# Last layer's weights loaded behind attention and quantised in the score block, x loaded in eight pieces, first choice of experts made in the score block

## The chip, the core and the metric

The kernel runs on one core of a Trainium2 chip. The core has TensorE (matrix products, with a separate load of its stationary operand), VectorE, ScalarE, GpSimd and SyncE, each with its own instruction queue; SyncE only issues transfers here. Sixteen DMA engines move data between the memory and the core. The metric is the time of one execution on the device in microseconds. In the program's names "bank" is one of the eight banks of PSUM, into which TensorE writes.

## What is computed

Two transformer layers over x (64 batches, 128 rows, 128 channels) with a context of 64 x 77 rows:

```python
x = x + _L0_xattn_ref(ctx_1024, ctx_1024, _layernorm(x, axis=-1), mask_Bx1xSxS2_ik1, L0_xattn_w_out, L0_xattn_b_out)
x = x + _L0_ffn_ref(_layernorm(x, axis=-1), L0_ffn_router_w, L0_ffn_correction_bias, L0_ffn_gate_w, L0_ffn_up_w, L0_ffn_down_w, L0_ffn_shared_gate_w, L0_ffn_shared_up_w, L0_ffn_shared_down_w)
x = x + _L1_xattn_ref(ctx_1024, _layernorm(x, axis=-1), L1_xattn_ln_m_g, L1_xattn_ln_m_b, L1_xattn_ln_l_g, L1_xattn_ln_l_b, L1_xattn_Wq, L1_xattn_Wkv, L1_xattn_Wout)
x = x + _L1_ffn_ref(_layernorm(x, axis=-1), L1_ffn_w_gate, L1_ffn_w_up, L1_ffn_w_down)
```

The first feed-forward part is a mixture of 16 experts in 4 groups. Its routing, per row: scores, the two best groups by the sum of their two best experts, the four best experts in them, weights that sum to one.

```python
scores = jax.nn.sigmoid(logits)
sb = scores + correction_bias
grp_top = jax.lax.top_k(sb.reshape(S, G, EPG), PER_GROUP_K)[0]
group_scores = grp_top.sum(axis=-1)
_, group_idx = jax.lax.top_k(group_scores, TOPK_GROUP)
...
_, topk_idx = jax.lax.top_k(masked, K)
w = w / (w.sum(axis=-1, keepdims=True) + 1e-20)
```

The last feed-forward part has its three weight matrices quantised to four bits in blocks of 32, and its activations in 16 bits:

```python
s = jnp.maximum(jnp.max(jnp.abs(wb), axis=-1, keepdims=True) / qmax, 1e-12)
wq = jnp.clip(jnp.round(wb / s), -qmax - 1.0, qmax) * s
```

## The kernel before

x stays in SBUF for the whole kernel, 64 batches of 128 rows on the 128 partitions. The program is a row of blocks, each ended by a barrier of all engines, so a block ends with its last engine:

- `load_first` (lines 217 to 326): SyncE issues x in four pieces of 16 batches (L247), and between the first and the second the three raw weight matrices of the last layer (L252, L253), 192 KB each; `w_out` of the first attention comes last (L257), and SyncE waits for it. VectorE takes row statistics of each batch (`statistics`, a loop of four a pass, L275), quantises the three matrices after the first piece (`quantise`, L280 to L286, seven instructions each, every one waiting for the one before), and after the low halves of two of them (L297) takes the statistics of the other three pieces. TensorE turns the quantised matrices (L306), ScalarE copies them (L321 to L325).
- `row_scales` (L329 on): mean and 1/root of all rows, on VectorE with one root on ScalarE; the first instruction is L358.
- `attention0`: 64 batches in a software pipeline. SyncE's order is written out by hand: the mask of four batches and four contexts a round (L465, L462), and in the rounds 1 to 6 two later weights ahead of the round's wait (L479). `prepare_weights` splits these later weights.
- `row_scales` again, then `ffn0`, which first calls `score_all` (L1079): groups of four batches; VectorE normalises the rows (`fr_xn`, L1140), TensorE turns them (L1122), ScalarE copies them twice (L1106, L1107), TensorE makes the logits (L1128), ScalarE the scores (L1110). Buffers are double; TensorE's order is transposes of group n, then logits of group n - 1. It is a loop of two groups a pass (`pipelined`, L53).
- The rest of `ffn0` works through 16 groups. VectorE's order is written by hand: it chooses the experts of eight batches at a time, in eight pieces (`best_pairs` to `expert_weights`, L826 to L902), spread over the products of the groups before. For the first eight batches the pieces stand in a row ahead of the pipeline. Then come the combining weights (L933) and the low part of the turned rows (`f_xT_lo`, L956), made from ScalarE's high part (`f_xT_hi`, L1018); TensorE's first product (L48) needs the low part.
- The second attention and the last feed-forward part follow; they use the quantised weights but are not touched.

## Time and profile before

| | us |
|---|---|
| median of 3 runs | 2507.07 |
| lowest, highest | 2505.0, 2507.42 |
| the profiled execution | 2506.4 |
| its span | 2504.5 |
| TensorE busy | 2279.4 (91%) |
| its weight load busy | 1886.6 (75%) |
| VectorE busy | 1829.1 (73%) |
| ScalarE busy | 1496.0 (60%) |
| GpSimd busy | 773.2 (31%) |

The span runs from the first to the last instruction of the profiled execution; 1.9 us of its time lie around it. Times in the rows are microseconds from the span's start. PE is TensorE, PEld its weight load, DVE VectorE, ACT ScalarE, POOL GpSimd, and a q behind a name is that engine's queue, which issues transfers and waits. Busy shares are of a stretch. A granted clock of 1.00 is 2.4 GHz and 0.50 is 1.2 GHz, the two levels there are.

### The profile page before, as it was taken

The page shows a single profiled execution, that of the slowest core. Times are in us where ns is not written, and L with a number is a line of the kernel's source. Part 1 is how long each engine was busy: PE and PEld are TensorE (multiplying, and loading weights), DVE is VectorE, ACT ScalarE, POOL GpSimd, SP SyncE. Part 2 cuts the span into 40 slices and gives each one's busy share as a digit, 9 for nine tenths or more (in the row PEclk, how much of TensorE's full clock was granted, in tenths as well). Part 3 has the DMA queues.
Part 4 walks back from the last instruction along what each step waited for, and adds up shares of the span by engine and source line. Part 5 has one row for each costly group of instructions (what it writes and reads, how often), then busy time and mean ns, then how long its engine had stood idle before and what let it go on. Part 6 is the DMA issues. An engine that isn't in the chain of part 4 may idle for free. (4 is left out here: it accounts for less than half of the span.)

```text
span 2504.5 us, 66589 instructions
## 1 busy us (share of the span) xinstructions
PE 2279.4 (91%) x21157; PEld 1886.6 (75%) x21157; DVE 1829.1 (73%) x4439; ACT 1496.0 (60%) x4301; POOL 773.2 (31%) x877
## 2 busy tenths in 40 slices
PE   2999998899979999999999999999999999798807
PEld 1777776788867888888888888888888888575407
DVE  6888887588856767666767767766767766477896
ACT  2666666433325666666666666666666666546965
POOL 2777775000002333333333333333333333340000
PEclk9999999599998999999999999999999999899958
DMA  3110000000000000000000000000000000000004
GB/s 90 45 40 12 14 14 3 1 1 0 0 3 4 6 4 5 5 5 4 5 4 5 5 5 5 4 5 4 5 5 5 4 5 4 4 0 1 0 0 135
DMA packets 54341, 29.26 MB, mean 12 GB/s; under 512 B 12385, under 2 KB 51938, under 8 KB 54290
## 3 DMA queue, kind: packets, MB, share of 16 engines
q1 hardware_dynamic: 54000, 28.55, 4.1%
q8 instruction: 27, 0.44, 0.1%
q14 instruction: 24, 0.20, 0.0%
q10 hardware_dynamic: 290, 0.07, 0.0%
HBM read 20.21 MB, written 8.39 MB: 11 GB/s over the span
## 5 line engine op out<-in xcount | busy, mean ns | idle before, releaser
L1252 POOL TENSOR_TENSOR a_probs<-a_probs,a_rden 128x410 f32<-128x410 f32 x512 | 451.7, 887 | 968.0 <-DVE a_rden L1275 968.0
L1378 ACT ACTIVATE a_probs<-bank,a_negmax 128x205 f32<-128x205 f32 x1024 | 435.0, 442 | 1.2 <-DVE a_negmax L1269 1.2
L1480 PE MATMUL bank<-ident,a_probs 128*128 128x128 f32 (+1 forms) x2048 | 336.3, 287 | 1.2 <-DVE a_turned_probs L1281 1.0
L1411 ACT CAST a_k_hi<-bank 128x412 fp32r<-128x412 f32 x256 | 128.6, 502 | 330.7 <-PE bank L50 326.4
L1269 DVE TENSOR_REDUCE a_negmax<-bank 128x2 f32<-128x410 f32 x512 | 274.3, 577 | 48.3 <-PE bank L1467 48.3
L1496 PE MATMUL bank<-a_turned_probs,a_v 128*64 128x128 f32 (+1 forms) x4096 | 281.6, 278 | 0.9 <-ACT a_turned_probs L1386 0.8
L1480 PEld LDWEIGHTS bank<-ident,a_probs 128*128 128x128 f32 (+1 forms) x2048 | 218.7, 144 | 72.6 <-issue 44.9
L1496 PEld LDWEIGHTS bank<-a_turned_probs,a_v 128*64 128x64 f32 (+1 forms) x4096 | 219.9, 136 | 28.0 <-ACT a_turned_probs L1386 1.0
L1281 DVE COPY a_turned_probs<-bank 128x512 f32<-128x512 f32 x320 | 219.2, 685 | 7.0 <-PE bank L1480 0.2
L1378 ACT ACTIVATION_READ_ACCUMULATOR a_probs<-bank,a_negmax 128x1 f32 x1024 | 220.1, 215 | 0.0
L1316 DVE TENSOR_TENSOR a_k_lo<-bank,a_k_hi 128x412 fp32r<-128x412 f32 x256 | 150.2, 587 | 70.7 <-ACT a_k_hi L1411 49.0
L637 ACT COPY a_turned_probs<-bank 77x512 f32<-77x512 f32 x256 | 135.9, 582 | 87.1 <-PE bank L700 87.1
L1310 DVE TENSOR_TENSOR a_q_lo<-bank,a_q_hi 128x512 fp32r<-128x512 f32 x128 | 88.5, 692 | 122.9 <-ACT a_q_hi L1406 122.9
L1275 DVE RECIPROCAL a_rden<-a_den 128x2 f32<-128x2 f32 x512 | 84.0, 164 | 121.3 <-ACT a_probs L1378 121.2
L48 PE MATMUL bank<-a_kv_hi,wk_hi 128*128 128x206 f32 x512 | 160.8, 314 | 9.7 <-DVE a_kv_lo L1305 1.7
L517 POOL TENSOR_TENSOR a_probs<-a_probs,a_rden 128x616 f32<-128x616 f32 x128 | 154.6, 1226 | 40.5 <-DVE a_rden L574 40.4
L1467 PE MATMUL bank<-a_k_hi,a_q_hi 64*128 64x206 f32 x1024 | 163.2, 315 | 1.3 <-DVE a_k_lo L1316 1.3
L1008 ACT ACTIVATE f_silu<-bank 128x512 f32<-128x512 f32 x96 | 57.4, 598 | 165.0 <-PE bank L50 165.0
L1400 ACT COPY a_v<-bank 128x512 f32<-128x512 f32 (+1 forms) x256 | 151.5, 592 | 0.0
L700 PE MATMUL bank<-ident,a_probs 128*77 128x128 f32 x1024 | 144.5, 274 | 0.3 <-POOL a_probs L517 0.3
L1514 PEld LDWEIGHTS bank<-a_kv,wq 128*128 128x128 f32 x1024 | 134.6, 192 | 13.0 <-DVE a_kv L1298 1.1
L49 PE MATMUL bank<-a_kv_lo,wk_hi 128*128 128x206 f32 x512 | 140.9, 275 | 0.0
(305 smaller groups left out, 5749.9 us busy)
## 6 DMA issues: line engine op xcount, KB each, us to landing
a_ctx<-in_ctx SPq DMA_DIRECT2D x128, 38.5 KB
x_parked<-x SPq DMA_DIRECT2D x64, 64.0 KB, 1.6
x<-x_parked SPq DMA_DIRECT2D x16, 256.0 KB, 2.9
out_x<-x SPq DMA_DIRECT2D x16, 256.0 KB, 2.4
a_mask<-in_mask SPq DMA_DIRECT2D x16, 154.0 KB, 2.5
gate_up_raw<-in_gate_up SPq DMA_DIRECT2D x1, 768.0 KB, 5.0
wq_by_dim<-in_wq SPq DMA_DIRECT2D x1, 512.0 KB, 5.1
wk_by_dim<-in_wk SPq DMA_DIRECT2D x1, 512.0 KB, 4.1
```

The costliest lines, as they stand in the source:

```text
L48: pe.matmul(out, a[0], b[0], start=start, stop=False)
L517: nc.gpsimd.tensor_tensor(probs[:, p, h, :], probs[:, p, h, :], rden[:, h].unsqueeze(2).to_broadcast([P, 8, S]), ALU.mult).then_inc(scaled, 1)
L700: mm = pe.transpose(PT[g % 2][0:S, i * P:(i + 1) * P], probs[:, p, 4 * g + i, :], T["ident"][:, :])
L1252: nc.gpsimd.tensor_tensor(probs[:, s % 4, :, :], probs[:, s % 4, :, :], rden[:, 2 * s:2 * s + 2].unsqueeze(2).to_broadcast([P, 2, J]), ALU ...
L1269: nc.vector.tensor_reduce(negmax[:, 2 * d:2 * d + 2, e], two(SCORES[d % 2][e])[:, :, 0:J], AX.X, ALU.max, negate=True).then_inc(max_done, 1)
L1281: nc.vector.tensor_copy(turnedP[:, s % 4, :, :, :], PT[:, :].rearrange("p (k h t) -> p k h t", k=2, h=2)).then_inc(kept_by_dve, 1)
L1316: nc.vector.tensor_tensor(k_lo[:, 2 * d:2 * d + 2, :], two(GB)[:, :, 0:W], k_hi[:, 2 * d:2 * d + 2, :].bitcast(F32), ALU.subtract).then_in ...
L1378: x = nc.scalar.activation(probs[:, s % 4, e, :], two(SCORES[s // 2 % 2][e])[:, s % 2, 0:J], ACT.Exp, bias=negmax[:, s, e:e + 1], accum_ou ...
L1400: nc.scalar.copy(v[0:rows, k, 8 * half:8 * half + 8, :], VB[0:rows, :].rearrange("p (h d) -> p h d", h=8)).then_inc(v_kept, 1)
L1467: mm = pe.matmul(two(SCORES[d % 2][e])[:, i, 0:W], a[rows, 2 * d + i, :], b[rows, 2 * d + i, :], start=(a is q_hi and b is k_hi), stop=(a ...
L1480: mm = pe.transpose(PT[0:rows, (2 * k + i) * P:(2 * k + i + 1) * P], probs[:, s % 4, i, at:at + rows], T["ident"][:, :])
L1496: mm = pe.matmul(NUM[64 * e:64 * e + 64, (u % 4) * P:(u % 4 + 1) * P], v[0:rows, k, 2 * u + e, :], turnedP[0:rows, u % 4, k, e, :], start= ...
```

## The change

- `load_first` keeps only x, in eight pieces of eight batches, and `w_out`; the statistics are written out, 64 in a row with a wait ahead of each eight. The quantising, turning and copying leave the block.
- The three raw matrices are loaded by SyncE in the rounds 1 to 3 of `attention0`, behind the two later weights of the round; `prepare_weights` waits for three transfers more.
- `score_all` is written out, 17 steps instead of a loop. VectorE quantises a matrix in two halves behind the rows of groups 1 and 2, 3 and 4, 5 and 6; TensorE turns them after groups 5, 7 and 9, ScalarE copies them after 6, 8 and 10; the low halves follow behind group 11's rows.
- The choice of experts moves unchanged into a function `expert_choice`, which hands its pieces out. Those of the first eight batches run in `score_all` behind the rows of groups 7 to 10, 12 and 13, and no longer ahead of the pipeline of `ffn0`.

```diff
@@ load_first, SyncE
-            q = NB // 4
-            load_x(0)
-            for k, name in enumerate(("w_gate", "w_up")):
-                sp.dma_start(raw[k][:, :, :].rearrange("p (j r) i -> p j (r i)", j=3), dram[name].rearrange("(j p) c -> p j c", p=P)).then_inc(w_in, 16)
-            sp.dma_start(raw[2][:, :, :].rearrange("p r i -> p (r i)"), dram["w_down"]).then_inc(w_in, 16)
-            load_x(1)
-            load_x(2)
-            load_x(3)
+            q = NB // 8
+            for k in range(8):
                 sp.dma_start(T["x"][:, k * q:(k + 1) * q, :],
                              dram["x"][k * q:(k + 1) * q].rearrange("b t c -> t b c")).then_inc(x_in[k], 16)
@@ load_first, VectorE
-            statistics(0)
-            dve.wait_ge(w_in, 48)
-            for k in range(3):
-                quantise(k)
-            for k in range(2):
-                dve.wait_ge(hi_ready, k + 1)
-                nc.vector.tensor_tensor(W["gu"][1][:, k, :, :], turned[:, k, :, :], W["gu"][0][:, k, :, :].bitcast(F32), ALU.subtract)
-            for k in range(1, 4):
-                statistics(k)
+            for k in range(8):
+                dve.wait_ge(x_in[k], 16)
+                for b in range(k * NB // 8, (k + 1) * NB // 8):
+                    nc.vector.bn_stats(T["x_stats"][:, b, :], T["x"][:, b, :])
@@ attention0, SyncE
             for i in range(1, spread):
                 for to, source in later[2 * i - 2:2 * i]:
                     sp.dma_start(to[tuple(slice(None) for _ in to.shape)], source).then_inc(loaded, 16)
+                if i < 3:
+                    to, source = T["f1_raw"][i - 1][:, :, :], dram[("w_gate", "w_up")[i - 1]]
+                    sp.dma_start(to.rearrange("p (j r) i -> p j (r i)", j=3), source.rearrange("(j p) c -> p j c", p=P)).then_inc(loaded, 16)
+                if i == 3:
+                    sp.dma_start(T["f1_raw"][2][:, :, :].rearrange("p r i -> p (r i)"), dram["w_down"]).then_inc(loaded, 16)
                 refill(i)
@@ ffn0, VectorE
-            best_pairs(slice(0, 8), 0)
-            best_of_groups(0)
-            compare_groups(0)
-            rank_groups(0)
-            drop_groups(0)
-            fourth_expert(0)
-            first_of_equals(0)
-            expert_weights(slice(0, 8), 0)
             pipelined_deep(dve, NG, step)
@@ score_all, ScalarE
+            def keep_weights(k):
+                act.wait_ge(turn_done, k + 1)
...
+                if n in (6, 8, 10):
+                    keep_weights(n // 2 - 3)
@@ score_all, TensorE
+            def turn_weights(k):
+                pe.wait_ge(chain, 7 * k + 7)
+                for j in range(3):
+                    mm = pe.transpose(WEIGHTS[k][:, j * P:(j + 1) * P], raw[k][:, 4 * j:4 * j + 4, :].rearrange("p r i -> p (r i)"), T["ident"][:, :])
+                mm.then_inc(turn_done, 1)
...
-            pipelined(pe, NG, step)
+                if n in (5, 7, 9):
+                    turn_weights((n - 5) // 2)
@@ score_all, VectorE
+            for n in range(NG):
                 wait(dve, turned, n - 1)
                 for k in range(4):
-                    nc.vector.tensor_scalar(xn[:, 1 - p, k, :], T["x"][:, 4 * n + k, :], T["mean"][:, 4 * n + k, :], T["rstd"][:, 4 * n + k, :],
+                    nc.vector.tensor_scalar(xn[:, n % 2, k, :], T["x"][:, 4 * n + k, :], T["mean"][:, 4 * n + k, :], T["rstd"][:, 4 * n + k, :],
                                             ALU.subtract, ALU.mult).then_inc(xn_ready, 1)
-            pipelined(dve, NG, step)
+                if n in (1, 3, 5):
+                    divide(n // 2)
+                if n in (2, 4, 6):
+                    round_weights(n // 2 - 1)
+                if n == 7:
+                    dve.wait_ge(score_ready, 2)
+                    choice.best_pairs(dve, slice(0, 8), 0)
+                    choice.best_of_groups(dve, 0)
+                if n == 8:
+                    choice.compare_groups(dve, 0)
+                    choice.rank_groups(dve, 0)
+                if n == 9:
+                    choice.drop_groups(dve, 0)
+                if n == 10:
+                    choice.fourth_expert(dve, 0)
+                if n == 11:
+                    low_weights(0)
+                    low_weights(1)
+                if n == 12:
+                    choice.first_of_equals(dve, 0)
+                if n == 13:
+                    choice.expert_weights(dve, slice(0, 8), 0)
```

VectorE's instructions in the load block, before: the end of the first piece's loop pass (`x_stats` are the statistics) and the start of the quantising.

```order
L275 BN_STATS x_stats<-x 128x6
L275 ISA
L275 REGISTER_ALU
L275 BN_STATS x_stats<-x 128x6
L273 REGISTER_ALU
L273 COMPARE_AND_BRANCH
L280 TENSOR_REDUCE f_weight_step<-f_gate_raw 128x12
L281 TENSOR_SCALAR f_weight_step<-f_weight_step 128x12
L282 RECIPROCAL f_weight_inverse<-f_weight_step 128x12
L283 TENSOR_TENSOR f_gate_raw<-f_gate_raw,f_weight_inverse 128x384
L284 TENSOR_SCALAR f_gate_raw<-f_gate_raw 128x384
L285 TENSOR_SCALAR f_gate_raw<-f_gate_raw 128x384
```

And now, from the block's start; the quantising is gone and all statistics stand in a row, without the loop's register and branch rows:

```order
L242 UNCONDITIONAL_BRANCH
L245 CAST identb<-ident 128x128
L246 COPY onerow_f<-ident 128x128
L250 BN_STATS x_stats<-x 128x6 x64
L223 UNCONDITIONAL_BRANCH
L282 UNCONDITIONAL_BRANCH
```

VectorE's instructions in the score block, before: a half of the loop pass and its end (`fr_xn` are the normalised rows of a group).

```order
L1140 ISA
L1140 REGISTER_ALU
L1140 TENSOR_SCALAR fr_xn<-x,x_mean,x_rstd 128x128
L1140 ISA
L1140 REGISTER_ALU
L1140 TENSOR_SCALAR fr_xn<-x,x_mean,x_rstd 128x128
L60 REGISTER_ALU
L60 COMPARE_AND_BRANCH
```

And now, behind the rows of groups 1 and 2 (`f_weight_step` and `f_weight_inverse` are the block scales). The second half of the first matrix and the first half of the second stand between the rows of two groups:

```order
L1134 TENSOR_SCALAR fr_xn<-x,x_mean,x_rstd 128x128 x4
L1123 TENSOR_SCALAR f_gate_raw<-f_gate_raw 128x384
L1124 TENSOR_SCALAR f_gate_raw<-f_gate_raw 128x384
L1125 TENSOR_TENSOR f_gate_raw<-f_gate_raw,f_weight_step 128x384
L1134 TENSOR_SCALAR fr_xn<-x,x_mean,x_rstd 128x128 x4
L1116 TENSOR_REDUCE f_weight_step<-f_up_raw 128x12
L1117 TENSOR_SCALAR f_weight_step<-f_weight_step 128x12
L1118 RECIPROCAL f_weight_inverse<-f_weight_step 128x12
L1119 TENSOR_TENSOR f_up_raw<-f_up_raw,f_weight_inverse 128x384
L1134 TENSOR_SCALAR fr_xn<-x,x_mean,x_rstd 128x128 x4
L1123 TENSOR_SCALAR f_up_raw<-f_up_raw 128x384
```

TensorE's instructions in the score block, before, in the loop pass (transposes of `fr_xn`, products with `router`):

```order
L1122 MATMUL bank<-ident,fr_xn 128x128 x4
L43 REGISTER_ALU
L1128 MATMUL bank<-router,fr_xT 128x16 x4
L1119 ISA
L1122 MATMUL bank<-ident,fr_xn 128x128 x4
L1128 MATMUL bank<-router,fr_xT 128x16 x4
```

And now, at groups 5 and 6; the three transposes of the first quantised matrix stand between the logits of one step and the transposes of the next:

```order
L1096 MATMUL bank<-router,fr_xT 128x16 x4
L1089 MATMUL bank<-ident,fr_xn 128x128 x4
L1096 MATMUL bank<-router,fr_xT 128x16 x4
L1081 MATMUL bank<-ident,f_gate_raw 128x128 x3
L1089 MATMUL bank<-ident,fr_xn 128x128 x4
L1096 MATMUL bank<-router,fr_xT 128x16 x4
```

VectorE's instructions where `ffn0` begins, before: the end of the first choice of experts, the first combining weights, and the next choice.

```order
L896 TENSOR_TENSOR f_weight<-f_weight,f_score 128x128
L898 TENSOR_REDUCE f_share<-f_weight 128x8
L900 TENSOR_SCALAR f_share<-f_share 128x8
L902 RECIPROCAL f_share<-f_share 128x8
L933 TENSOR_TENSOR f_combine<-f_weight,f_share 128x4x48
L828 TENSOR_TENSOR f_biased<-f_score,router_bias 128x128
L831 TENSOR_TENSOR f_pair_max<-f_biased 128x64
L832 TENSOR_TENSOR f_pair_min<-f_biased 128x64
L956 TENSOR_TENSOR f_xT_lo<-f_xT_all,f_xT_hi 128x512
```

And now, from the end of the choice in the score block (the rows up to L1134) over the block's border; the combining weights follow the border at once:

```order
L796 RECIPROCAL f_share<-f_share 128x8
L1134 TENSOR_SCALAR fr_xn<-x,x_mean,x_rstd 128x128 x8
L1028 UNCONDITIONAL_BRANCH
L850 UNCONDITIONAL_BRANCH
L883 TENSOR_TENSOR f_combine<-f_weight,f_share 128x4x48
L722 TENSOR_TENSOR f_biased<-f_score,router_bias 128x128
L725 TENSOR_TENSOR f_pair_max<-f_biased 128x64
L726 TENSOR_TENSOR f_pair_min<-f_biased 128x64
L906 TENSOR_TENSOR f_xT_lo<-f_xT_all,f_xT_hi 128x512
```

## Rows read from the trace of the kernel before

**Rows 1.** The page, 40 slices of 62.6 us: TensorE busy tenths, granted clock

```profile
PE   2999998899979999999999999999999999798807
...
PEclk9999999599998999999999999999999999899958
```

**Rows 2.** Order in time, load block: start, us, engine, line, output<-input, count, idle before

```profile
0.81 0.89 SPq L247 DMA_DIRECT2D x<-in_x  x1
...
7.56 1.04 DVE L275 BATCH_NORM_STATS2 x_stats<-x  x4 [4.66 <-DMA x<-in_x]
...
12.17 0.54 DVE L280 TENSOR_REDUCE f_weight_step<-f_gate_raw 128x12 f32<-128x384 f32 x1
12.52 3.52 SPq L257 DMA_DIRECT2D w_out<-in_w_out  x1
...
13.80 0.36 DVE L284 TENSOR_SCALAR f_gate_raw<-f_gate_raw 128x384 f32<-128x384 f32 x1
...
15.19 0.55 DVE L280 TENSOR_REDUCE f_weight_step<-f_up_raw 128x12 f32<-128x384 f32 x1
...
22.20 2.77 DVE L275 BATCH_NORM_STATS2 x_stats<-x  x12
...
35.94 0.98 DVE L275 BATCH_NORM_STATS2 x_stats<-x  x4 [0.22 <-issue]
...
37.23 0.27 DVE L358 TENSOR_TENSOR rows_mean_gap<-x_stats 128x64 f32<-128x64 f32 x1 [0.31 <-PEq L223]
```

**Rows 3.** Stretches: length, busy us of PE, PEld, DVE, ACT, POOL, clock, DMA, GB/s

```profile
16.00:18.00 2.00, 0.11 (x1) 0.00 (x0) 1.86 (x5) 0.99 (x2) 0.00 (x0) 1.00 1.05 289
...
19.00:20.00 1.00, 0.14 (x1) 0.00 (x0) 0.92 (x3) 0.79 (x2) 0.00 (x0) 1.00 0.23 53
```

**Rows 4.** Transfers issued from 12 to 24 us: count, size, us from issue to landing

```profile
w_out<-in_w_out SPq DMA_DIRECT2D x1, 64.0 KB, 7.5
```

**Rows 5.** Waits of SyncE's queue, the whole span: us in total, times, longest

```profile
SPq L462 <- POOL a_v_by_head L509: 199.8, 60, 4.1
```

**Rows 6.** Order in time, score block

```profile
437.77 2.14 DVE L1140 TENSOR_SCALAR fr_xn<-x,x_mean,x_rstd 128x128 f32<-128x128 f32 x8 [0.55 <-PEq L334]
...
452.06 0.90 PEld L1122 LDWEIGHTS bank<-ident,fr_xn 128*128 128x128 f32 x4
...
452.95 1.83 PEld L1128 LDWEIGHTS bank<-router,fr_xT 128*128 128x128 f32 x8
...
453.64 1.12 DVE L1140 TENSOR_SCALAR fr_xn<-x,x_mean,x_rstd 128x128 f32 x4 [1.34 <-PE bank L1122]
...
454.52 0.90 PEld L1122 LDWEIGHTS bank<-ident,fr_xn 128*128 128x128 f32 x4
```

**Rows 7.** Stretches of the score block, and of the whole time at the lower clock

```profile
440.00:478.00 38.00, 38.00 (x187) 37.95 (x186) 15.63 (x56) 20.48 (x47) 0.00 (x0) 0.50 0.00 0
426.20:494.30 68.10, 48.75 (x224) 46.48 (x224) 37.14 (x135) 31.50 (x62) 1.14 (x3) 0.50 0.00 0
```

**Rows 8.** Order in time, end of the score block and start of the feed-forward block

```profile
478.71 0.22 ACT L1110 ACTIVATE f_score<-bank 128x64 f32<-128x64 f32 x1 [1.48 <-PE bank L1128]
...
480.81 0.29 DVE L828 TENSOR_TENSOR f_biased<-f_score,router_bias 128x128 f32<-128x128 f32 x1 [9.11 <-POOL f_score L815]
...
481.46 0.61 ACT L1018 CAST f_xT_hi<-f_xT_all 128x512 fp32r<-128x512 f32 x1
...
484.12 0.18 DVE L864 TENSOR_SCALAR f_third<-f_second 128x32 f32<-128x32 f32 x1
...
488.93 0.36 DVE L933 TENSOR_TENSOR f_combine<-f_weight,f_share 128x192 f32<-128x192 f32 x1
...
489.81 0.68 DVE L956 TENSOR_TENSOR f_xT_lo<-f_xT_all,f_xT_hi 128x512 fp32r<-128x512 f32 x1
...
490.55 0.80 PE L48 MATMUL bank<-f_xT_hi,gate_up_hi 128*128 128x512 f32 x1
```

**Rows 9.** Stretches at attention's start and at the feed-forward block's start

```profile
50.00:60.00 10.00, 8.34 (x64) 6.22 (x63) 8.52 (x24) 5.19 (x16) 7.87 (x9) 0.83 0.01 4
...
494.00:496.00 2.00, 2.00 (x11) 1.64 (x11) 1.89 (x14) 1.10 (x2) 0.00 (x0) 0.91 0.00 0
```

More of the change, by code:

```diff
@@ L17 @@
+from collections import namedtuple
 from contextlib import ExitStack
@@ L765, in ffn0 @@
         score = core.sb("f0_score", [P, NB + 8, 16], F32)
-        score_all(nc, T, bank, xT_all, score)
+        choice = expert_choice(nc, T, core, score)
+        score_all(nc, T, bank, xT_all, score, choice)
         rows_r = core.sb("f0_expert_rows_r", [P, 4, P], F32R)
@@ L1076, in _, with score_all @@
             pipelined_deep(pe, NG, step)
-def score_all(nc, T, bank, xT_all, score):
+def score_all(nc, T, bank, xT_all, score, choice):
     NB = T["batches"]
     NG = NB // 4
+    W = T["ffn1"]
+    raw = T["f1_raw"]
     with ExitStack() as stack:
@@ L1099, in _ @@
             nc.scalar.preload_act_table(ACT.Sigmoid)
-            def step(b, n, p):
-                q = 1 - p
-                if n is not None:
+            def keep_weights(k):
+                act.wait_ge(turn_done, k + 1)
+                turned_weights = WEIGHTS[k][:, 0:384].rearrange("p (j c) -> p j c", j=3)
+                if k == 2:
+                    nc.scalar.copy(W["down"][:, :, :], turned_weights)
+                    return
+                nc.scalar.copy(weights[:, k, :, :], turned_weights).then_inc(weights_kept, 1)
+                act.wait_ge(weights_kept, k + 1)
+                nc.scalar.copy(W["gu"][0][:, k, :, :], weights[:, k, :, :]).then_inc(hi_ready, 1)
@@ L1104, in step @@
+            for n in range(NG + 1):
+                if n < NG:
                     act.wait_ge(turned, n + 1)
                     wait(act, logits_done, n - 1)
-                    nc.scalar.copy(xT[:, q, :], TURN[q][:, :]).then_inc(xT_ready, 1)
-                    nc.scalar.copy(xT_all[:, n, :], TURN[q][:, :]).then_inc(xT_kept, 1)
-                if b is not None:
+                    nc.scalar.copy(xT[:, n % 2, :], TURN[n % 2][:, :]).then_inc(xT_ready, 1)
+                    nc.scalar.copy(xT_all[:, n, :], TURN[n % 2][:, :]).then_inc(xT_kept, 1)
+                if n > 0:
+                    b = n - 1
@@ L1119, in step @@
+            for n in range(NG + 1):
+                if n < NG:
                     pe.wait_ge(xn_ready, 4 * n + 4)
@@ L1132, in _, with then, wide, divide @@
         @block.vector
         def _(dve):
-            def step(b, n, p):
-                if n is None:
-                    return
+            steps = 0
+            def then(instruction):
+                nonlocal steps
+                instruction.then_inc(chain, 1)
+                steps += 1
+                dve.wait_ge(chain, steps)
+            def wide(t, k):
+                return t[:, k, :].unsqueeze(2).to_broadcast([P, 12, 32])
+            def divide(k):
+                w = raw[k][:, :, :]
+                then(nc.vector.tensor_reduce(step[:, k, :], w, AX.X, ALU.max, apply_absolute_value=True))
+                then(nc.vector.tensor_scalar(step[:, k, :], step[:, k, :], 1.0 / 7.0, 1e-12, ALU.mult, ALU.max))
+                then(nc.vector.reciprocal(inverse[:, k, :], step[:, k, :]))
+                then(nc.vector.tensor_tensor(w, w, wide(inverse, k), ALU.mult))
@@ new lines, in round_weights, with low_weights @@
+            def round_weights(k):
+                w = raw[k][:, :, :]
+                then(nc.vector.tensor_scalar(w, w, ROUND, -ROUND, ALU.add, ALU.add))
+                then(nc.vector.tensor_scalar(w, w, 7.0, -8.0, ALU.min, ALU.max))
+                then(nc.vector.tensor_tensor(w, w, wide(step, k), ALU.mult))
+            def low_weights(k):
+                dve.wait_ge(hi_ready, k + 1)
+                nc.vector.tensor_tensor(W["gu"][1][:, k, :, :], weights[:, k, :, :], W["gu"][0][:, k, :, :].bitcast(F32), ALU.subtract)
@@ L2051, in build @@
                 "headmask": core.sb("headmask", [P, 4], F32),
+                "f1_raw": [core.sb(f"f1_{n}_raw", [P, 12, 32], F32) for n in ("gate", "up", "down")],
                 "tri": core.sb("tri", [P, 4, 4], F32),
@@ L2078, in build @@
                 attention0(nc, dram, T, bank, later, loaded)
[L2079 removed]
+                prepare_weights(nc, T, bank, raw, loaded, len(later) + 3)
             if stop_after >= 2:
```

274 lines of the change are left out of this document (117 added, 157 removed).

## The prediction

> **What bounds the kernel now.** I read the page's 40 slices of 62.6 us first, the row of TensorE and the row of its clock [rows 1]. TensorE is nearly full almost everywhere; the first slice has a 2, and the eighth (438 to 501 us) has an 8 with a clock digit of 5. The change touches these two, so what it is worth has to be read there, and not from shares of the span.
>
> The first place is the load block. The order in time [rows 2] shows VectorE there from its first statistics at 7.56 us to the next block's first instruction at 37.23 us, which stood idle 0.31 us only: VectorE ends the block, at 36.92 us. The stretches [rows 3] show that the DMA engines were saturated (289 GB/s) until 19.2 us (a busy share of 0.23 in the slice from 19 us) and then stood still. The last transfer, w_out, was issued at 12.52 us and landed 7.5 us later, at 20.0 us [rows 2, 4]. So 17 us of VectorE work lie behind the last byte.
>
> The second place is the score block. TensorE is busy 38.00 of 38 us there, its weight load nearly as much, and its clock stands at 0.50, the lower level of 1.2 GHz [rows 7]. One group of four batches takes from the first LDWEIGHTS of its transposes at 452.06 to that of the next at 454.52, 2.46 us, while VectorE works 1.12 us and stands idle 1.34 us [rows 6]. TensorE is the bound there, VectorE has room.
>
> The third is the start of the feed-forward block. VectorE runs the choice of experts for the first eight batches alone, from 480.81 to 488.93 us, 8.12 us with nothing beside it; only then come the first combining weights, xT_lo at 489.81, and TensorE's first product at 490.55 us [rows 8].
>
> **Part 1, the load block.** Removed from VectorE: 21 quantising instructions and two subtractions. One matrix takes from 12.17 to 15.19 us, 3.02 us, and the whole from 12.17 to 22.20 us, 10.0 us [rows 2]. Also removed: the loop's own cost (VectorE stood idle 0.22 us ahead of the four statistics at 35.94 us; the 12 in a row at 22.20 us take 2.77 us, 0.231 us each). What is late next is either the data or the 64 statistics in a row.
> - By the data: 0.59 MB of weights no longer go ahead of w_out; at 289 GB/s that is 2.0 us, so w_out lands at 18.0 and the last piece of x at about 17.8 us. Eight statistics follow: 8 x 0.231 = 1.85, end at 19.7 us.
> - By VectorE: the first megabyte had landed at 7.56 us; half of it needs 0.52/0.289 = 1.8 us less, so work starts at about 5.75 us. 64 x 0.231 = 14.8, end at 20.5 us.
>
> A piece brings eight batches in 1.8 us and they cost 1.85 us, so the two are nearly level; I take the later, 20.5 us. The next block then starts at 20.8 instead of 37.23: **-16.4 us**. The lower bound is the data alone (-17.2). The upper bound is a statistics instruction that never overlaps the one before: alone it lasts 0.29 us (0.98 for the four at 35.94 us less 3 x 0.231, [rows 2]), and 64 x 0.29 = 18.6 gives an end at 24.4 (-12.5). I take the first, since the 12 in one row ran at 0.231.
>
> TensorE and ScalarE lose nine transposes and five copies in the load block; they were hidden behind VectorE, so they give nothing here.
>
> **Part 2, the three loads behind attention.** SyncE issues them in its first three rounds, each between the later weights and the wait for the mask. They are 192 KB each, 0.7 us at 289 GB/s, in a stretch in which the DMA engines are nearly idle. Queued behind them on SyncE are the mask and four contexts of the round. SyncE stood waiting for VectorE's and GpSimd's progress there, 199.8 us in 60 waits for the values alone [rows 5], 3.3 us each, so it has time to give. Nobody in attention waits for ctx but at its start. Cost **0**; if that cover were gone, three transfers of 0.7 us, 2 us or so.
>
> **Part 3, the score block.** TensorE gets nine more transposes in three places. Four of them take 452.06 to 452.95, 0.89 us [rows 6], so nine take 2.0 us, and TensorE has no idle time to hide them in: +2.0. VectorE gets everything else. Its work up to group 5's rows, which TensorE wants, is 6 x 1.12 = 6.7 us of rows plus two matrices, 2 x 3.02 = 6.0 us [rows 2, 6]. From 437.77 us [rows 6] that leads to 450.5 us. TensorE began that group at 452.06 - 2.46 = 449.6 us. So VectorE comes late by 0.9 us, say **1.0** with the handshakes. After that TensorE falls behind by its own transposes, and the rest fits: the choice costs 8.1 us in seven groups, its first two parts together 3.3 us (480.81 to 484.12, [rows 8]), against 1.34 us of idle time per group and up to 2.46 us of lead, since xn has two buffers. Over 14 groups VectorE has 14 x 1.12 + 9.1 + 8.1 + 1.0 = 33.9 us of work, TensorE 14 x 2.46 + 2.0 + 1.0 = 37.4. ScalarE gets five copies, of which only two fall in any one group; its copy of the next rows moves back by some tenths, and the logits that read it come a group later. Sum for this block **+3.0 us**. Bounds: +1 if VectorE's lag and the transposes overlap, and +11 if every added microsecond of VectorE beyond its idle time were exposed (18.2 added less 6 to 7 us of idle time that meets them in the right group).
>
> A rule speaks for another outcome. The rows show TensorE busy all of 38 us at the lower level, and it stays there until 494 us [rows 7, 9]. The Trainium skill (TensorE: Matmul & The Clock Gate, What's actually happening) says that activity releases the throttle. By that rule the block should have run at full clock already; the trace speaks against it, so it only feeds the third rival, with a small chance.
>
> **Part 4, the start of feed-forward.** The 8.12 us chain is gone; what is late next is not the combining weights (480.81 + 0.36) but ScalarE's xT_hi, which runs 481.46 to 482.07 [rows 8]. xT_lo follows and takes 0.68 us, and TensorE starts at 482.85 instead of 490.55: **-7.7 us**. Bounds: -8.1 if xT_hi came earlier, -6.5 if the transposes of the combining weights at the low clock queue ahead. The clock rose at 494.4, 3.9 us after the first product [rows 8, 9]; if it comes up to 4 us later or earlier relative to the work, half of that, 2 us, is lost or won. The same holds for attention's start, where a mean of 0.83 over 50 to 60 us means 3.4 us at the lower level [rows 9]. I take 0 for both, and put 2 us in the range.
>
> **Sum.** -16.4 + 0 + 3.0 - 7.7 = -21.1 us. On the profiled execution's 2506.4 us that is 2485.3; the median of the runs lies 0.7 above it, so the forecast is **2486.0 us**.
>
> **The rivals.**
> 1. *The load block is paced by statistics or pieces.* Eight transfers instead of four, each with its own landing, and statistics that do not overlap while data arrives (in the rows of 7.56 us four took 1.04 us, a little more than 0.98). Then it ends at 24.4 us: -12.5 + 3.0 - 7.7 = -17, 2490 us. Against it: VectorE ran straight-line code through the saturated stretch without gaps. Chance 0.10.
> 2. *The score block becomes VectorE's.* The added chains wait for their own results one by one, and each group that gets a part starts its rows late; +11 instead of +3: -13, 2494 us. For it: a group with the first half of a matrix costs 1.12 + 1.63 = 2.75 us, over TensorE's 2.46. Against it: the two halves together with two groups' rows are 5.3 against 4.9 us, and only three times. Chance 0.07.
> 3. *The clock rises inside the score block*, since TensorE gets more transposes. TensorE's group would halve to 1.2 us and VectorE would be the bound: 16 x 1.12 + 9.1 + 8.1 + 1.0 = 36.1 us from 437.77, 473.9, plus some 2.3 for the last group, 476.2. The forecast has the block's last score at 478.9 + 3.0 = 481.9, so this gives 5.7 more: -26.8, 2480 us. Against it: 16 groups of the same mix did not raise it. Chance 0.05.
> 4. *Slower: attention's clock stays down.* Attention's first products now come 16 us after the start, out of a longer rest of TensorE, which no longer transposes weights at 15 to 22 us. The score block shows that a busy TensorE can stay at 1.2 GHz, 68 us in all [rows 7]. Attention keeps TensorE nearly full, so each microsecond there at the low level costs half of it; at 43 us of low clock the gain is spent, and 100 us of it, a quarter of the block, would end at 2486 + 50 = 2536 us. Against it: before, it came back after 3.4 us with the same mix of work [rows 9]. Chance 0.02.
> 5. *It does nothing that can be measured*, because the load block is held by something else than VectorE. The 0.31 us of idle time in the last row of [rows 2] speaks against it. Chance 0.02.
>
> **How the numbers follow.** The forecast, with its own 2483 to 2489, gets 0.74. The range: from 2480, which takes in the risen clock (rival 3) and the data bound with a lucky clock, to 2492, which takes in rival 1 with 2 us of clock. Rival 2's 2494, rivals 4 and 5 and half of the overruns in between stay outside, some 0.15. A measurement of this kernel can tell about 0.2%, 5 us, from no change. Every case but rivals 4 and 5 is faster by far more than that: faster 0.96, same 0.02, slower 0.02.
>
> **What would show it.** In the changed kernel's profile: the first row of the first row-scale block near 20.8 us, with the DMA engines quiet from 17.2; the last statistics back to back at 0.23 us. In the score block the clock still at 0.50, and the last score 3 us further from the block's first row than before (41.2 us): 44.2. Three transposes of raw weights, 0.67 us each, inside it. From the last score's end (478.93 before, [rows 8]) to TensorE's first product 3.9 us instead of 11.6. Attention unchanged but for its start. The forecast is wrong if VectorE shows gaps of a microsecond in the load block, if TensorE waits for fr_xn in more than the first groups, or if the clock level over the score block or attention's first 20 us differs.

## The result and the profile after

| | before | after |
|---|---|---|
| median us | 2506.12 | 2483.01 |
| lowest to highest, 4 runs each | 2505.0 to 2507.42 | 2481.1 to 2483.94 |
| profiled execution, its span | 2506.4, 2504.5 | 2481.1, 2479.3 |

The ratio of the times is 0.9907, with a 95% interval of 0.9889 to 0.9924: the change is worth 23.1 us by the medians, where 21.1 was forecast. The two profiled executions lie 25.3 us apart, and it is these that the rows below divide up. The forecast of 2486.0 rests on the three runs known then (median 2507.07); the fourth moved the median of before to 2506.12, so the time missed by 3.0 us and the change by 2.0.

The page of the changed kernel, to be held against [rows 1]: the first slice of TensorE went from 2 to 4 and the eighth from 8 to 9. The clock's digits in the seventh and eighth slice are 8 and 6, where they were 9 and 5: the low stretch is still there and starts earlier.

```profile
PE   4999998999979999999999999999999999798807
...
PEclk9999998699989999999999999999999999899958
```

**The load block.** Order in time of the changed kernel, beside [rows 2]:

```profile
0.76 11.20 SPq L237 DMA_DIRECT2D x<-in_x  x8
...
4.96 1.64 DVE L250 BATCH_NORM_STATS2 x_stats<-x 128x6 f32<-128x128 f32 x8 [0.57 <-DMA x<-in_x]
...
10.42 1.65 DVE L250 BATCH_NORM_STATS2 x_stats<-x 128x6 f32<-128x128 f32 x8 [0.16 <-DMA x<-in_x]
...
12.00 1.68 SPq L239 DMA_DIRECT2D w_out<-in_w_out  x1
...
15.88 3.39 DVE L250 BATCH_NORM_STATS2 x_stats<-x 128x6 f32<-128x128 f32 x16 [0.17 <-DMA x<-in_x]
...
19.58 0.27 DVE L294 TENSOR_TENSOR rows_mean_gap<-x_stats 128x64 f32<-128x64 f32 x1 [0.31 <-PEq L223]
```

The next block starts at 19.58 instead of 37.23 us, 17.65 us earlier. Eight statistics take 1.64 us, and VectorE waits for x ahead of each eight but the third (0.10 to 0.57 us): it is now slightly faster than the data. The last piece of x landed at 17.61 us. The stretches, beside [rows 3], show the transfers end in the slice from 17 us:

```profile
16.00:17.00 1.00, 0.00 (x0) 0.00 (x0) 1.00 (x6) 0.00 (x0) 0.00 (x0) 1.00 1.16 280
17.00:18.00 1.00, 0.00 (x0) 0.00 (x0) 0.90 (x5) 0.00 (x0) 0.00 (x0) 1.00 0.13 32
```

**The score block and what follows it.** Order in time of the changed kernel, beside [rows 6, 8]:

```profile
421.63 2.14 DVE L1134 TENSOR_SCALAR fr_xn<-x,x_mean,x_rstd 128x128 f32<-128x128 f32 x8 [0.55 <-PEq L270]
...
423.83 0.72 PEld L1089 LDWEIGHTS bank<-ident,fr_xn 128*128 128x128 f32 x4 [0.31 <-DVE fr_xn L1134]
...
434.00 0.76 PEld L1089 LDWEIGHTS bank<-ident,fr_xn 128*128 128x128 f32 x4
...
436.30 0.69 PEld L1081 LDWEIGHTS bank<-ident,f_gate_raw 128*128 128x128 f32 x3
...
436.98 0.87 PEld L1089 LDWEIGHTS bank<-ident,fr_xn 128*128 128x128 f32 x4
...
460.30 0.90 PEld L1089 LDWEIGHTS bank<-ident,fr_xn 128*128 128x128 f32 x4
...
464.87 0.22 ACT L1071 ACTIVATE f_score<-bank 128x64 f32<-128x64 f32 x1 [1.48 <-PE bank L1096]
...
467.00 0.36 DVE L883 TENSOR_TENSOR f_combine<-f_weight,f_share 128x192 f32<-128x192 f32 x1 [9.14 <-POOL f_score L848]
...
467.64 0.61 ACT L960 CAST f_xT_hi<-f_xT_all 128x512 fp32r<-128x512 f32 x1
...
468.29 0.69 DVE L906 TENSOR_TENSOR f_xT_lo<-f_xT_all,f_xT_hi 128x512 fp32r<-128x512 f32 x1 [0.34 <-ACT f_xT_hi L960]
...
469.04 0.80 PE L49 MATMUL bank<-f_xT_hi,gate_up_hi 128*128 128x512 f32 x1
```

From the second group's transposes to the last group's TensorE takes 423.83 to 460.30, 36.47 us. Before, the same stretch was 439.97 to 474.14, 34.17 us:

```profile
439.97 0.71 PEld L1122 LDWEIGHTS bank<-ident,fr_xn 128*128 128x128 f32 x4 [0.31 <-DVE fr_xn L1140]
...
449.61 0.90 PEld L1122 LDWEIGHTS bank<-ident,fr_xn 128*128 128x128 f32 x4
...
474.14 0.90 PEld L1122 LDWEIGHTS bank<-ident,fr_xn 128*128 128x128 f32 x4
```

The difference of 2.30 us has two parts. Up to group 5 (434.00 and 449.61) no transposes were added, and TensorE takes 434.00 - 423.83 = 10.17 us against 9.64: VectorE's lag, 0.53 us. From there on it is 26.30 against 24.53, 1.77 us, and it lies in the three groups that have the nine added transposes (2.98, 3.13 and 3.13 us instead of 2.46). After the last score, TensorE's first product comes 4.17 us later (464.87 to 469.04) instead of 11.84 (478.71 to 490.55), 7.67 us less. The clock is low all the while, 61.65 us where it was 68.10 [rows 7]:

```profile
410.95:472.60 61.65, 50.34 (x229) 48.17 (x230) 44.47 (x157) 33.46 (x67) 1.14 (x3) 0.50 0.00 1
```

**What else differs.** Between the start of the first row-scale block and the last statistics of attention lie 391.37 us after and 389.86 before: attention lost 1.5 us. The last statistics, before and after:

```profile
427.09 0.29 DVE L582 BATCH_NORM_STATS2 x_stats<-x 128x6 f32<-128x128 f32 x1
```

```profile
410.95 0.29 DVE L523 BATCH_NORM_STATS2 x_stats<-x 128x6 f32<-128x128 f32 x1
```

The feed-forward loop gained 0.06 us per group of four batches (15.04 for 15.10), 0.8 us from its first statistics to its last (206.36 for 207.20). The second attention's start gained 2.4 us (55.83 for 58.22 from the last statistics ahead of it to its first), and there the clock was low for longer before: 0.70 over 40 us is 24 us at the lower level, 0.85 is 12 us. The first row is of before, the second of after:

```profile
740.00:780.00 40.00, 27.23 (x180) 20.65 (x182) 22.36 (x59) 16.24 (x51) 6.51 (x8) 0.70 0.02 5
```

```profile
720.00:760.00 40.00, 29.76 (x231) 23.23 (x231) 23.48 (x60) 19.57 (x62) 8.55 (x11) 0.85 0.02 5
```

The sum is -17.65 + 1.5 + 2.30 - 7.67 - 0.8 - 2.4 = -24.7 of the 25.3 us.

### The profile page after: what moved, and what is told of

The parts are those of the page before. It is cut to its first block and busy times, and to the rows that moved or that the text cites. A ratio compares the mean times of both kernels' runs of the same rounds, so it can differ in the third digit from the quotient of the medians.

```text
span 2479.3 us, 66241 instructions
## 1 busy us (share of the span) xinstructions
PE 2275.3 (92%) x21157; PEld 1886.3 (76%) x21157; DVE 1824.2 (74%) x4439; ACT 1496.3 (60%) x4300; POOL 771.6 (31%) x877
```

## The experiments

The first theory is the prediction's: the load block and the head of the feed-forward block give the gain, each by itself, and the score block takes a little back. Its rivals: the pieces of x alone do it; the score block's addition is VectorE's; the attention's 1.5 us is the place of tiles or of the instructions. Ratios are to runs of the kernel before on the same chip.

**One part alone.** `choice_only` has the load block of before and no work on weights in the score block. From the changed kernel:

```diff
@@ score_all, VectorE
-                if n in (1, 3, 5):
-                    divide(n // 2)
-                if n in (2, 4, 6):
-                    round_weights(n // 2 - 1)
...
-                if n == 11:
-                    low_weights(0)
-                    low_weights(1)
@@ score_all, TensorE
-                if n in (5, 7, 9):
-                    turn_weights((n - 5) // 2)
@@ score_all, ScalarE
-                if n in (6, 8, 10):
-                    keep_weights(n // 2 - 3)
```

> The kernel before with one part of the change: the first choice of experts inside the score block. Loading and quantising stay as they were, and so does the load block's time. Theory (the parts add, and VectorE has room in the score block): the score block takes 41.2 us from its first rows to its last score as before, TensorE's first product comes 3.9 to 4.2 us after the last score instead of 11.6 to 11.8; the time falls by 7.7 us, to about 2498.4 where before is 2506.1. Rival (the added chains delay the rows of the groups that carry them): the score block grows by some of the 8.1 us, at the worst by 3 us, and the gain is only 5 us.

Measured: 2496.82 us, ratio 0.9966 (0.9951 to 0.998), 9.7 us by the medians where 7.7 were expected; 0.8 us of the rest is the feed-forward loop, and the other 1.2 us stay open. The whole choice costs TensorE nothing, since its transposes run from 439.95 to 474.12, again 34.17 us, and the first product comes 4.14 us after the last score:

```profile
439.95 0.71 PEld L1139 LDWEIGHTS bank<-ident,fr_xn 128*128 128x128 f32 x4 [0.31 <-DVE fr_xn L1182]
...
474.12 0.90 PEld L1139 LDWEIGHTS bank<-ident,fr_xn 128*128 128x128 f32 x4
...
478.69 0.22 ACT L1123 ACTIVATE f_score<-bank 128x64 f32<-128x64 f32 x1 [1.48 <-PE bank L1146]
...
482.83 0.80 PE L49 MATMUL bank<-f_xT_hi,gate_up_hi 128*128 128x512 f32 x1
```

`weights_only` is the changed kernel with the choice ahead of the pipeline again:

```diff
@@ score_all, VectorE
-                if n == 7:
-                    dve.wait_ge(score_ready, 2)
-                    choice.best_pairs(dve, slice(0, 8), 0)
-                    choice.best_of_groups(dve, 0)
...
@@ ffn0, VectorE
+            choice.best_pairs(dve, slice(0, 8), 0)
+            choice.best_of_groups(dve, 0)
...
+            choice.expert_weights(dve, slice(0, 8), 0)
             pipelined_deep(dve, NG, step)
```

> The changed kernel with the first choice of experts put back ahead of the feed-forward pipeline. Theory (the parts add): 7.7 us slower than the changed kernel, about 2490.7 where that is 2483.0; the load block ends at 19.3 us, the score block is 2.3 us longer than before because of TensorE's nine transposes and the first groups. Rival (VectorE's load in the score block is what cost the 2.3 us): with the choice gone from it the score block is back within 0.5 us of before, and the kernel is only 6 us slower than the changed one. In attention the drift of 0.11 us a loop pass against before stays, since its cause is not the choice.

Measured: 2492.31 us, 0.9943 (0.9926 to 0.996). The row-scale block starts at 19.84 us, and the transposes take 423.60 to 460.08, 36.48 us: the 2.3 us in the score block belong to the weights alone, not to the choice. The time is 9.3 us over the changed kernel's 2483.0, where 7.7 were expected; in the profile 7.69 lie at the start of feed-forward and 2.1 in the second attention's start, of which more below. The medians give -9.7 for the choice and -14.2 for the weights against before's 2506.5, -23.9 together, against -23.1 for both at once: the parts add.

**Pieces.** `pieces_only` has x in eight pieces and straight-line statistics, but loads the weights behind x and quantises them in the load block, behind the statistics. `four_pieces` is the changed kernel with four pieces.

```diff
@@ pieces_only, from before
-            q = NB // 4
+            q = NB // 8
-            load_x(0)
+            for k in range(8):
+                load_x(k)
...
-                with dve.Fori(k * NB // 16, (k + 1) * NB // 16) as i:
-                    for b in range(4):
-                        nc.vector.bn_stats(T["x_stats"][:, 4 * i + b, :], T["x"][:, 4 * i + b, :])
+                for b in range(k * NB // 8, (k + 1) * NB // 8):
+                    nc.vector.bn_stats(T["x_stats"][:, b, :], T["x"][:, b, :])
...
-            statistics(0)
+            for k in range(8):
+                statistics(k)
@@ four_pieces, from the changed kernel
-q = NB // 8
-for k in range(8):
+q = NB // 4
+for k in range(4):
...
-                for b in range(k * NB // 8, (k + 1) * NB // 8):
+                for b in range(k * NB // 4, (k + 1) * NB // 4):
```

> The kernel before with x in eight pieces, its statistics written out and all ahead of the quantising; the weights are loaded behind x and quantised in the load block after the statistics. Theory (the load block is VectorE's work behind the data; pieces and writing out give the part of the gain that is not the quantising): statistics end at about 19 us as in the changed kernel, the quantising takes 9.1 us and the low halves about 2, so the block ends at 30.3 instead of 36.9 us, and the kernel is 6.5 us faster than before, about 2499.8. Rival (the gain of the load block is the quantising alone, 10 us): the block ends near 36.5, no gain.

> The changed kernel with x in four pieces of 16 batches instead of eight of 8. In the changed kernel the load block is paced by the data (VectorE waited 0.16 to 0.40 us for each piece, eight statistics take 1.64 us, the data of eight 1.8 us). Theory (what counts is the statistics left behind the last byte): 16 statistics instead of 8 follow it, +1.7 us in the load block, and the kernel is 1 to 2 us slower. Rival (each transfer has a fixed cost, so fewer are better): the last byte lands 0.5 us or more earlier than 18 us, and the block ends no later than with eight pieces.

Measured: `pieces_only` 2499.63 us, 0.9978 (0.9969 to 0.9988). Its row-scale block starts at 30.93 us, 6.3 us earlier than before, with the quantising still in the block and behind the data:

```profile
17.80 1.64 DVE L272 BATCH_NORM_STATS2 x_stats<-x 128x6 f32<-128x128 f32 x8 [0.17 <-DMA x<-in_x]
...
20.10 0.55 DVE L277 TENSOR_REDUCE f_weight_step<-f_gate_raw 128x12 f32<-128x384 f32 x1 [0.66 <-DMA f_down_raw<-in_w_down]
...
30.93 0.27 DVE L354 TENSOR_TENSOR rows_mean_gap<-x_stats 128x64 f32<-128x64 f32 x1 [0.70 <-PEq L223]
```

So of the 17.65 us in the load block 6.3 come from loading and taking statistics in another way (pieces, written-out statistics and their place ahead of the quantising, not told apart here), and 11.35 (30.93 to 19.58) from taking the weights out. `four_pieces` 2486.54 us, 0.9918 (0.9902 to 0.9935). Sixteen statistics wait for the last quarter of x, and the next block starts 1.96 us later than with eight pieces: 1.55 are the longer row of statistics (3.19 for 1.64), 0.4 the last landing, 18.02 for 17.61. So fewer transfers did not bring the data earlier, and that rival fell:

```profile
18.04 3.19 DVE L250 BATCH_NORM_STATS2 x_stats<-x 128x6 f32<-128x128 f32 x16 [0.40 <-DMA x<-in_x]
...
21.54 0.27 DVE L294 TENSOR_TENSOR rows_mean_gap<-x_stats 128x64 f32<-128x64 f32 x1 [0.31 <-PEq L223]
```

`loop_stats` is the changed kernel with the statistics of a piece as a loop of four a pass, which prices the loop:

```diff
-for b in range(k * NB // 8, (k + 1) * NB // 8):
-    nc.vector.bn_stats(T["x_stats"][:, b, :], T["x"][:, b, :])
+with dve.Fori(k * NB // 32, (k + 1) * NB // 32) as i:
+    for b in range(4):
+        nc.vector.bn_stats(T["x_stats"][:, 4 * i + b, :], T["x"][:, 4 * i + b, :])
```

> The changed kernel with the statistics of each piece in a loop of four a pass, as before the change, instead of written out. Theory (the loop's own 0.22 us a pass now lies on the path, since the data of four batches comes in 0.9 us and a pass takes 1.2): 16 passes of 1.2 us from 5.0 us on end at 24.2 instead of 19.3 us, and the kernel is 4.9 us slower, about 2488. Rival (the data hides it): no more than the last piece's two passes, 0.5 us.

Measured: 2496.96 us, 0.9957 (0.994 to 0.9974), 13.6 us over the changed kernel's 2483.4 in the same session. The load block explains 5.9 of them:

```profile
24.17 0.98 DVE L251 BATCH_NORM_STATS2 x_stats<-x  x4 [0.22 <-issue]
...
25.46 0.27 DVE L295 TENSOR_TENSOR rows_mean_gap<-x_stats 128x64 f32<-128x64 f32 x1 [0.31 <-PEq L223]
```

Four statistics and the loop take 1.20 us, against 0.82 for four of the eight written out. The rest was in no theory: a pass of attention's loop (four batches) takes 23.97 us instead of 23.35, and attention, from its first statistics of the context to its last of x, 391.8 instead of 382.8, though not one instruction of attention was changed. These waits of attention (70 to 370 us) are among those of `loop_stats`; in the changed kernel the first comes to 31.3 us in 52 times, and the second is not there:

```profile
POOL a_probs L459 <- DVE a_rden L516: 46.6, 63, 1.2
...
PEld bank L628 <- DVE a_mask_bias L487: 8.0, 12, 0.7
```

```profile
POOL a_probs L458 <- DVE a_rden L515: 31.3, 52, 0.6
```

The wait for the mask's bias falls once in each pass, 12 times in 300 us: VectorE comes late with it at the head of the loop. The kernel before has a loop of statistics too and a pass of 23.24 us, so a loop by itself does not do it.

**Attention's 1.5 us.** A pass takes 23.24 us before and 23.35 after. `before_pad` is before with an unused tile of 1152 numbers a partition, as much as the three raw matrices, which moves the tiles behind it; `pe_same` is the changed kernel with nine idle transposes in the load block, so that TensorE has again about as many instructions ahead of attention as before:

```diff
@@ before_pad
+"pad": core.sb("pad", [P, 1152], F32),
@@ pe_same
+@block.tensor
+def _(pe):
+    for k in range(3):
+        pe.wait_ge(ident_in, 16)
+        for j in range(3):
+            mm = pe.transpose(bank[k][:, j * P:(j + 1) * P], T["ident"][:, :], T["ident"][:, :])
+        mm.then_inc(filled, 1)
```

> The kernel before with an unused tile of 4608 bytes a partition, the size of the three raw matrices, where the change puts them. The changed kernel's attention loses 0.11 us in each loop pass of four batches (1.8 us in all) and its feed-forward loop wins 0.12 us a pass (1.2 us over the block), although the loops' instructions are the same. Theory A (the tiles' addresses, moved by the three raw matrices): this kernel shows the same 0.11 a pass in attention and the whole time goes up by 0.5 to 2 us. Theory B (where the instructions lie in their memory, or the phase between engines at the loop's start): this kernel's attention keeps its pass of 23.24 us and the time is that of before within noise.

> The changed kernel with nine transposes of the identity on TensorE in the load block, which nobody reads and which stand where the nine transposes of weights stood before, so that TensorE's instructions of attention lie as far into its program as before. In the changed kernel TensorE stands idle 0.37 us instead of 0.26 us at the start of each loop pass of attention, a pass takes 23.354 instead of 23.240 us, and 15 passes lose 1.6 us. Theory (where TensorE's instructions lie decides what a jump back costs): the pass is 23.24 again and the kernel gains 1.4 us, to about 2481.5. Rival (another engine's program, or the three loads of SyncE): the pass stays at 23.35 and the time is the changed kernel's within noise. The load block, which ends with VectorE at 19.3 us, stays as it is.

Measured: `before_pad` 2506.92 us, 1.0001 (0.9991 to 1.0011), its pass 23.24: the place of the tiles is not it. `pe_same` 2481.02 us, 0.99 (0.9884 to 0.9917), its pass 23.23: this restores it. From the first row-scale block to attention's last statistics it takes 389.83 us, as before's 389.86, and it has the three new loads. The other profiles agree: the pass is 23.23 or 23.24 us in every kernel with nine transposes in the load block (`choice_only` and `pieces_only` among them), and 23.35 in those without them (`weights_only`, `four_pieces` and `warm1` too), `loop_stats` apart. By the times alone `pe_same` can't be told from the changed kernel; by the trace it can. The first key products of a batch wait for ScalarE's probabilities. In 70 to 370 us of before, after and `pe_same`, in this order:

```profile
PE bank L683 <- ACT a_probs L631: 10.3, 51, 0.3
```

```profile
PE bank L624 <- ACT a_probs L572: 11.8, 51, 0.4
```

```profile
PE bank L633 <- ACT a_probs L581: 10.3, 51, 0.3
```

The 1.5 us more over 13 passes are the 0.11 us per pass. They fall in the first batch of a pass, where the product waits 0.37 us instead of 0.25, here in the changed kernel and in `pe_same`:

```profile
215.44 0.42 PE L624 MATMUL bank<-a_k_by_head_hi,a_q_hi 32*128 32x308 f32 x4 [0.37 <-ACT a_probs L572]
```

```profile
214.80 0.41 PE L633 MATMUL bank<-a_k_by_head_hi,a_q_hi 32*128 32x308 f32 x4 [0.25 <-ACT a_probs L581]
```

**The clock in the score block.** TensorE is busy 20.00 of 20 us there (from 440 to 460 us), with its clock at the lower level. `warm1` and `warm2` put one and two products of 128x512 ahead of each of the 17 steps; their results go to a bank that nobody reads. `same_warm3` and `same_warm4` are `pe_same` with three and four.

```diff
+def fill():
+    hi = T["gate_up"][0]
+    for _ in range(1):            # 1, 2, 3 or 4
+        pe.matmul(bank[7][:, :], hi[:, 0, 0, :], hi[:, 0, 0:4, :].rearrange("p j c -> p (j c)"), start=True, stop=True)
@@ score_all, TensorE, each step
+    fill()
```

> The changed kernel with one product of 128 x 512 (split weights by themselves, read by nobody) on TensorE ahead of each of the 17 steps of the score block. In the changed kernel the block runs at a granted clock of 0.50 with TensorE busy throughout. Theory A (the rival of the risen clock: more streamed work raises the clock): the clock reaches 1.00 inside the block, a group's time falls from 2.46 us to VectorE's 2.2 us or so, the block from 43.5 to 38 or 39 us, the first products of the feed-forward block run at full clock (2 us less): 5 to 7 us faster, about 2477. Theory B (the clock stays at 0.50): each product costs 0.43 us, 17 of them 7.3 us, so about 2490.

> As with one such product, but two ahead of each step. Theory A: the clock rises if it did not with one; a group then takes 1.2 us of its own work and 0.43 us of fillers at full clock, still under VectorE's, so again 5 to 7 us faster than the changed kernel. Theory B (clock stays): 14.6 us slower, about 2497.6.

Measured: `warm1` 2491.89 us, 0.9943 (0.9927 to 0.996), `warm2` 2493.57 us, 0.9949 (0.9933 to 0.9966). One product a step leaves the clock low and costs its own time: from attention's last statistics to the feed-forward loop's first takes 105.9 us instead of 98.2, 0.45 us for each of the 17. With two it rose and fell back in the profiled execution, and the same stretch took 109.1 us.

> As with four such products, but three. Theory: if the clock holds, the same 2475 to 2477 us, since VectorE is the bound either way; if it holds in part of the executions only, they fall into two groups, near 2476 and near 2495 to 2500 us, as with two products.

> The kernel with TensorE's idle transposes in the load block (pass of 23.24 us in attention), and four products of 128 x 512, read by nobody, ahead of each step of the score block. With two such products the clock rose for 6.8 us in the profiled execution and one execution of nine took 2478 us, 15 us less than the others. Theory (enough streamed work raises the clock for good): the clock reaches 1.00 in the score block's first 10 us and stays, a group then costs VectorE's 2.2 us, the block takes 39 to 41 us instead of 43.3, and the feed-forward block's first products run at full clock: 2475 to 2477 us. Rival (it does not hold): 68 products of 0.43 us, up to 29 us slower than without.

Measured, with the changed kernel run again as `after_again` beside them:

> The changed kernel once more, to stand beside the next ones on the same chip: 2483 us within 1.5, a pass of attention of 23.35 us. Its profile shows how the clock falls in attention's first 20 us and around the second attention's start, which differs from execution to execution of one program (2 to 3 us).

| | median us | lowest to highest | ratio to before |
|---|---|---|---|
| after_again | 2483.40 | 2481.53 to 2484.97 | 0.9906 (0.9889 to 0.9922) |
| same_warm4 | 2479.18 | 2475.24 to 2481.0 | 0.9883 (0.9867 to 0.99) |
| same_warm3 | 2476.74 | 2475.86 to 2478.36 | 0.9878 (0.9861 to 0.9894) |

Stretches at the same place, of `after`, `warm2` and `same_warm3`:

```profile
440.00:450.00 10.00, 10.00 (x51) 10.00 (x50) 9.65 (x46) 6.11 (x16) 0.00 (x0) 0.50 0.00 1
```

```profile
426.00:432.00 6.00, 5.14 (x37) 4.07 (x37) 5.75 (x19) 3.60 (x9) 0.00 (x0) 1.00 0.00 0
433.00:483.00 50.00, 46.91 (x192) 42.44 (x192) 26.72 (x106) 21.52 (x47) 1.14 (x3) 0.50 0.00 1
```

```profile
408.00:425.00 17.00, 9.39 (x37) 7.92 (x37) 11.73 (x32) 8.59 (x13) 0.00 (x0) 0.52 0.00 1
426.00:459.00 33.00, 31.82 (x231) 27.66 (x230) 26.84 (x106) 19.42 (x49) 0.00 (x0) 1.00 0.00 1
460.00:466.00 6.00, 4.55 (x12) 3.47 (x13) 4.80 (x19) 2.96 (x5) 0.49 (x2) 0.50 0.01 3
467.00:500.00 33.00, 31.89 (x181) 26.96 (x180) 28.04 (x84) 11.69 (x21) 0.00 (x0) 1.00 0.00 1
```

With three, 33 us of the score block ran at the upper level, with VectorE busy 26.84 of them: from attention's last statistics to the feed-forward loop's first took 93.3 us instead of 98.2. It is the fastest kernel of the study, 30.6 us under before and 6.7 under the changed kernel beside it; no execution of the two overlaps. 4.9 us of the 6.7 lie in the score block, and 1.6 in attention's passes, which it has from `pe_same`; against `pe_same` itself the same stretch is 5.6 us shorter (93.3 for 98.9). With four products the clock rose too, but the stretch took 96.5 us, and the time missed the expected 2475 to 2477 us by 2.

## Why the prediction was right, and where not

The forecast was 2486.0 in a range of 2480 to 2492; 2483.0 was measured. Step by step:

- **The load block**, -16.4 forecast, -17.65 in the traces. The mechanism was right and two terms of VectorE's side mis-sized: "64 x 0.231 = 14.8", as eight statistics in a row took 1.64 us, 0.205 each, and the start of 5.75 us, which was 4.96. The two sides were called nearly level and the later taken; it was the other one. The data pace the block (the last piece landed at 17.61 us, forecast 17.8), and the gain went 0.45 us past the bound of -17.2. Rival 1, statistics that do not overlap, fell: they ran faster than forecast, not slower.
- **The three loads behind attention**, 0. The place of the loads was never tried alone. Attention lost 1.5 us, but `pe_same` has the same loads, and its attention takes 389.83 us as before's 389.86, so the cost of 0 holds. For attention as a whole the step "Attention unchanged but for its start" failed: code ahead of it changed the head of its loop.
- **The score block**, +3.0 forecast, +2.30 in the traces. Transposes 1.77 for 2.0, VectorE's lag 0.53 for 1.0. `weights_only` shows the same 2.3, `choice_only` nothing: the choice's 8.1 us vanish in VectorE's idle time. With this rival 2, a score block bound by VectorE, fell.
- **The start of feed-forward**, -7.7 forecast, -7.67 in the traces. The chain lies now as said: xT_hi, xT_lo, product.
- **The clock.** Rival 3, a clock that rises by the nine transposes, didn't come. The kernels with three and four idle products a step showed that a risen clock shortens the block, and what it is worth: 4.9 us with three, their own time included, against the 5.7 written down. The cited rule of the Trainium skill (TensorE: Matmul & The Clock Gate, What's actually happening: activity releases the throttle) has both on its record here: an engine without an idle microsecond stayed at 1.2 GHz, and more products in the same place raised it. Rival 4, a clock that stays down in attention, didn't come either; from 30 to 40 us it was 0.83, as it had been from 50 to 60 [rows 9]:

```profile
30.00:40.00 10.00, 8.27 (x57) 6.00 (x52) 7.42 (x21) 4.22 (x14) 5.46 (x7) 0.83 0.03 8
```

- **Not in the sum**: the feed-forward loop's 0.8 us, which `choice_only` and `weights_only` have as well (15.04 a group) and `pieces_only` and `before_pad` don't (15.10). What they share is the written-out score block and the function `expert_choice`; why it moves a later loop was not tried. And the second attention's start, 55.8 to 59.5 us in the profiles of this study. No part of the change stands with it: `four_pieces`, `weights_only` and `choice_only` have 57.9 to 58.0, `pieces_only` has 55.9, the changed kernel 55.8 in both of its profiles. It goes with the time that the clock was low around it: 55.8 to 55.9 us in the three profiles with 14 us of it, 57.8 to 58.2 in the eight with 20, 58.2 and 58.3 in two with 24, 59.5 in the one with 27. Whether that time is chance or belongs to the kernel stays open.

The misses are -1.25, +1.5, -0.7 and -0.8, and with them the -21.1 becomes -22.3; with the 2.4 us of the second attention it is the -24.7 of the rows. The medians' -23.1 lies between. That the forecast came so near is in part luck, since the largest two misses are of opposite sign.

## What to carry to other kernels

A block that ends with one engine's chain gives up that chain in full when its work fits into the idle time of the same engine elsewhere: look for a stretch where another engine is the bound, count the idle time per step, and charge the other engine only for the instructions that it gets itself. Splitting a load takes away the work that waits for the last piece: from four to eight pieces the block ended 1.96 us earlier, 1.55 of it for that reason. A TensorE that is always busy may still run at its lower clock; look at the granted clock, and try idle products there before rewriting the work.

## What the runs showed that was not expected

- Instructions far ahead of a loop change its pass: 23.24, 23.35 or 23.97 us with the same loop body. Restoring TensorE's nine instructions brought the first value back (`pe_same`); a change in VectorE's load block alone gave the last one. That it is where the code lies is the reading left once the tiles were excluded, and no more than argued; which property of that place matters was not tried.
- The loop of statistics cost twice: 0.38 us for each four against straight-line code (0.22 us stood as an idle gap; within a pass the statistics began 0.23 us apart instead of 0.19, each as long as before), and 9 us in the attention after it.
- With fillers, the clock's answer was uneven: at two a step, one of nine executions took 2478.17 us at a mean clock of 0.970 and the other eight 2492.97 to 2497.94 (the profiled one with a rise of under 7 us); at three, all four lay within 2.5 us. So the same program with two a step can take two times, 15 us apart.
